# A graph layer on one core: the order of the statistics in the late score steps, denser fills, a later second softmax part and filler products

## The chip, the cores and the metric

The kernel runs on one core of a Trainium2 chip. The metric is device time in microseconds (us), the median of several executions. One further execution was profiled; every row in this document comes from such a profile. PE is TensorE, DVE is VectorE, ACT is ScalarE, POOL is GpSimd, and SP is SyncE, which here only issues DMAs.

## The reference

There are 50,000 nodes with 256 features, 12,500 edges sorted by destination, and 8 heads. What is computed, cut to its core:

```python
h = relu(layernorm(x))                                   # no weights
Q, K, V = h @ Wq, h @ Wk, h @ Wv
scores = einsum('ehd,ehd->eh', Q[dst], K[src]) * SCALE   # per edge and head
attn_max = zeros(n, H).at[dst].max(scores)
w = exp(scores - attn_max[dst])
w = w / (segment_sum(w, dst)[dst] + 1e-8)
out = zeros(n, H, D).at[dst].add(V[src] * w) @ Wo_w + Wo_b
out = layernorm(h + out, ln1_g, ln1_b)
ffn = gelu(out @ ffn_w1 + ffn_b1) @ ffn_w2 + ffn_b2
return x + layernorm(out + ffn, ln2_g, ln2_b)
```

## The kernel before

The program has three stages on the same engines, and each engine's order of work is written out by hand.

**Score stage.** The 98 blocks of 128 edges form 25 groups of four (the last has two). Step s = 0 to 24 does the products of group s and, at the same time, the preparation of later groups. POOL gathers the rows of x for destinations (`a_xd`, side 0) and sources (`a_xs`, side 1), three groups deep. DVE takes their statistics (`bn_stats`, `bn_aggr`, then `a_veps`) and, after ACT's square root, a refined reciprocal root (`inverse_root`, five small instructions that end with `a_nmr`). ACT normalises the rows into `a_hd` and `a_hs` (L316). PE transposes them (L380); ACT copies a high part (L284), and DVE takes the low part (`low_part`, L234). PE then makes Q and K (L358) and V (L366) with three products each, ACT copies K to `a_ksb` (L278), DVE multiplies Q by K in two halves (`products`, L216) and sums per head (`head_sums`, L225).

DVE's order in a step has two forms, chosen by `AHEAD = 12`. In steps before 12: products, low part of side 0, head sums, statistics of side 1 of group s+2, low part of side 1, `inverse_root(s+2)`, statistics of side 0 of group s+3. ACT takes the square root of group s+2 behind the score copy. From step 12 on: statistics of both sides of group s+2, then products, low part of side 0, head sums, `inverse_root(s+2)`, low part of side 1. ACT takes the root early, behind the high part of side 0.

**Fills, scores and the first softmax part.** The table `agg_scratch` (51,200 rows) must hold the bias of the output projection before messages are added to it. SP issues two fills of 1 MB in each of the 25 steps (L131), each from one bias row per partition read eight times. In program order after them, a step's SP work is the wait for the step's score copy, four small stores of scores (L144) and a hop of the softmax. The softmax over destinations is cut into two parts of the edges: part 0 in pieces k = 0 to 9, at the ends of DVE's steps 12 to 22, with its exponentials on ACT at step 15; part 1 in the message stage, in pieces after DVE's groups 1 to 9, with its exponentials on ACT at group 3. Piece 0 reads scores loaded by SP (`load_scores`, L490) after all score stores have landed.

**Message stage.** For each of 25 groups PE spreads the two weight rows over features (`Bs`, L819; `As`, L822), DVE multiplies by V (L896, `c_msg`) and scans (L905, `c_total`), PE adds the bias and multiplies by Wo in plain float32 (L832, L835), ACT copies to `c_rows` (L1057), and POOL scatters the last row of each destination into the table (L1149), after a wait for all fills. PE's order for group s is: `Bs` and `As` of group s+1, then the output product of group s. The first `Bs` and `As` come out of the score stage's last step (`first_products`).

**Node stage.** 98 groups of 512 nodes, from about 470 us to the end: no line of it is touched.

Of the kernel before, what the change touches and what calls it, by code (L numbers as in the profile page):

```python
# [18 lines left out]
N, E, D, H, F = 50000, 12500, 256, 8, 512  # L19
# [16 lines left out]
NB = -(-N // P)  # L36
NFILL = 2 * EG
FR = -(-N // (P * NFILL))
NP = P * NFILL * FR
SKIP = 1 << 17  # L40
G1 = 12
# [11 lines left out]

Programs = namedtuple("Programs", "sync gpsimd vector scalar tensor")
Joints = namedtuple("Joints", "load first_loads constants weights casts first_products")
Kept = namedtuple("Kept", "bias_row cols score spread row_of wo_rows bias_hi bias ones")
Shared = namedtuple("Shared", "ident_done places_free h_done lo_done v_out prod_done s_out filled stored ab_out")


def edge_blocks(g):  # L60
    return min(GT, EB - g * GT)
# [6 lines left out]
def score_stage(nc, kept, sb, sem, banks, ident, shared, softmax, x, ends_cols, wq, wk, wv, wo_b, vt, score_dram, agg_dram):  # L68
# [4 lines left out]
    idx = sb("a_idx", [P, EG * 2 * GT], i32)  # L73
    w_hi = [sb(f"a_w{n}_hi", [P, KD, D], f32r) for n in "qkv"]
    w_lo = [sb(f"a_w{n}_lo", [P, KD, D], f32r) for n in "qkv"]
    bias_row, cols, score = kept.bias_row, kept.cols, kept.score
    stats = sb("a_stats", [P, 4, 2, GT, 6])
    mv = sb("a_mv", [P, 4, 2, GT, 2])
    veps = sb("a_veps", [P, 4, 2, GT])
# [27 lines left out]
        sem("a_std_done"), sem("a_guess_done"), sem("a_square_done"), sem("a_slope_done"))  # L107
    cols_done = sem("a_cols_done")
    WARM, IDLE = 88, 18
    FIRST, AHEAD = -2, 12  # L110

    def there(g):
        return 0 <= g < EG
# [2 lines left out]
    def programs(messages):  # L116

        def sync(sp):
            sp.dma_start(idx[:], ends_cols).then_inc(idx_in, 16)
            for raw, w in zip(w_raw, (wq, wk, wv)):  # L120
                sp.dma_start(raw, w.rearrange("(k p) n -> p k n", p=P)).then_inc(w_in, 16)
            sp.dma_start(bias_row[:], wo_b.broadcast_to([P, D])).then_inc(bias_in, 16)
            sp.wait_ge(bias_in, 16)
            for side in range(2):
                sp.wait_ge(gathered[side][0], 16 * GT)
            table = agg_dram.rearrange("(n p r) d -> n p r d", n=NFILL, p=P)
            for s in range(EG):
                if s == EG - 2:
                    messages.first_loads(sp)
                for n in range(2 * s, 2 * s + 2):  # L130
                    sp.dma_start(table[n], bias_row[:].rearrange("p (r d) -> p r d", r=1)  # L131
                                 .broadcast_to([P, FR, D])).then_inc(filled, 16)
                if s == 1:
                    softmax.load(sp)
                    messages.load(sp)
                if s == 5:
                    softmax.hop_flags(sp)
                if s == G1:
                    for r in range(2):
                        sp.wait_ge(stored[r], 16 * GT * ((G1 + 1 - r) // 2))  # L140
                    softmax.load_scores(sp, 0)
                sp.wait_ge(s_out, s + 1)
                for j in range(edge_blocks(s)):
                    sp.dma_start(score_dram[:, bass.ds(s * GR + j * P, P)], score[s % 2][j * H:(j + 1) * H, :])\  # L144
                      .then_inc(stored[s % 2], 16)
                for k in softmax.DURING_SCORES.get(s, ()):
                    softmax.hop(sp, 0, k)
# [119 lines left out]
        def scalar(act):  # L267
            act.wait_ge(shared.ident_done, 2)
            nc.scalar.activation(square[:, 3], ident[:, 0:2 * GT].rearrange("p (s j) -> p s j", j=GT), ACT.Sqrt)
            act.wait_ge(w_split, 3)  # L270

            def key_copy(s, c):
                if there(s) and 2 * c < edge_blocks(s):
                    at = slice(2 * c, 2 * c + 2)
                    act.wait_ge(k_done, 2 * s + c + 1)
                    if s >= 1:
                        act.wait_ge(prod_done, 2 * s + c - 1)
                    nc.scalar.copy(ksb[:, at, :], K[:, at, :]).then_inc(k_out, 1)  # L278

            def high_part(g, side):  # L280
                if there(g):
                    act.wait_ge(t_done[side], g + 1)
                    for c in range(KD):
                        nc.scalar.copy(ht_hi[side][:, c, 0:edge_blocks(g) * P], T[:, c, 0:edge_blocks(g) * P]).then_inc(hi_done[side], 1)  # L284

            def value_copies(s):
                if there(s):
                    for c in range(KD):
                        act.wait_ge(v_done, KD * s + c + 1)
                        w = edge_blocks(s) * P  # L290
                        nc.scalar.copy(vt[:, c, bass.ds(s * GR, w)], V[c][:, 0:w]).then_inc(v_out, 1)

            def root(g):
                if there(g):
                    act.wait_ge(veps_done, g + 1)
                    nc.scalar.activation(std[:, g % 4], veps[:, g % 4], ACT.Sqrt).then_inc(std_done, 1)

            def score_copy(s):
                if there(s):
                    act.wait_ge(s_done, s + 1)  # L300
                    if s >= 2:
                        act.wait_ge(stored[s % 2], 16 * GT * (s // 2))
                    nh = edge_blocks(s) * H
                    nc.scalar.mul(score[s % 2][0:nh, :], S[0:nh, 0:P], SCALE).then_inc(s_out, 1)

            def normalise(g, side, rows):
                if there(g):
                    r = g % 4
                    if 0 in rows:
                        act.wait_ge(nmr_done, g + 1)  # L310
                        act.wait_ge(gathered[side][g % XG], 16 * (GT * (g // XG) + edge_blocks(g)))
                        if g >= 1:
                            act.wait_ge(t_done[side], g)
                    rows = [j for j in rows if j < edge_blocks(g)]
                    for j in rows:
                        ins = nc.scalar.activation(h[side][:, j, :], xg[side][g % XG][:, j, :], ACT.Relu,  # L316
                                                   bias=nmr[:, r, side, j:j + 1], scale=rstd[:, r, side, j:j + 1])
                    if edge_blocks(g) - 1 in rows:
                        ins.then_inc(h_done[side], 1)

            for s in range(FIRST, EG):
                key_copy(s, 0)
                normalise(s + 1, 1, (2, 3))
                key_copy(s, 1)
                high_part(s + 1, 0)
                if s >= AHEAD:
                    root(s + 2)
                if s == 10:
                    act.wait_ge(shared.places_free, 3)
                if s == EG - 1:  # L330
                    messages.casts(act, 0)
                value_copies(s)
                high_part(s + 1, 1)
                score_copy(s)
                if s < AHEAD:
                    root(s + 2)
                if s == EG - 1:
                    messages.casts(act, 1)
                normalise(s + 2, 0, (0, 1, 2, 3))
                normalise(s + 2, 1, (0, 1))  # L340
                if s == softmax.EXP_DURING_SCORES:
                    softmax.scalar(act, 0)
# [79 lines left out]
class Softmax:  # L422

    DURING_SCORES = {12: (0,), 13: (1,), 14: (2,), 16: (3,), 17: (4,), 18: (5,), 19: (6,), 20: (7,), 21: (8,), 22: (9,)}
    EXP_DURING_SCORES = 15
    DURING_MESSAGES = {1: (0,), 2: (1,), 3: (2,), 4: (3,), 5: (4,), 6: (5,), 7: (6, 7), 8: (8,), 9: (9,)}
    EXP_DURING_MESSAGES = 3

    def __init__(self, nc, kept, sem, shared, dst_windows, score_dram, ab_dram, dst):
        self.nc, self.shared = nc, shared  # L430
# [156 lines left out]
def message_node_stage(nc, kept, sb, sem, banks, ident, shared, softmax, vt, dst_cols, next_cols, wo, wo_b, ab_dram, agg_dram,  # L587
# [137 lines left out]
    def weights(dve):  # L725
# [17 lines left out]
        dve.wait_ge(prep, 7)  # L743
        nc.vector.tensor_copy(bias_raw[:, 0:1], ident[0:2, 0:1]).then_inc(shared.places_free, 2)

    def first_products(pe):
        pe.wait_ge(prep, 7)
        pe.wait_ge(cast_done, 1)
# [62 lines left out]
    def tensor(pe):  # L811
        for s in range(EG):
            g = s + 1
            if g < EG:
                w = edge_blocks(g) * P
                pe.wait_ge(cast_done, g + 1)
                pe.wait_ge(msg_done, KD * g)
                for c in range(KD):
                    nc.tensor.matmul(Bs[:, c, 0:w], spread[0][:, c, :], ab[g % 4][:, 0:w], start=True, stop=True).then_inc(b_done, 1)  # L819
                pe.wait_ge(total_done, KD * g)  # L820
                for c in range(KD):
                    nc.tensor.matmul(As[:, c, 0:w], spread[1][:, c, :], ab[g % 4][:, 0:w], start=True, stop=True).then_inc(a_done, 1)  # L822
            r = s % 2
            pe.wait_ge(total_done, KD * s + KD)
            if s == 0:
                pe.wait_ge(shared.v_out, KD * EG)
            elif s == 1:
                pe.wait_ge(shared.s_out, EG)
            else:
                pe.wait_ge(rows_done, s - 1)  # L830
            for j in range(edge_blocks(s)):
                nc.tensor.matmul(Y[r][:, j, :], ones[:], bias[:], start=(j % 2 == 0), stop=False, skip_group_check=True)  # L832
# [309 lines left out]

    def gpsimd(pool):
        pool.wait_ge(index_done, 1)
        pool.wait_ge(shared.filled, 16 * NFILL)
        for g in range(EG):
            pool.wait_ge(rows_done, g + 1)
            for j in range(edge_blocks(g)):
# [59 lines left out]
def program(nc, x, ends_cols, dst_row_cols, next_cols, dst_windows, wq, wk, wv, wo, wo_b, g1, b1, fb2, g2, b2,  # L1208
            g1_col, b1_col, fb1_col, w1, w2, out):
    with ExitStack() as ctx:  # L1210
# [7 lines left out]
        def sem(name):  # L1218
# [7 lines left out]
                        sem("a_filled"), [sem(f"a_stored{r}") for r in range(2)], sem("b_ab_out"))  # L1226
        windows = vt[:].rearrange("p k e -> p (k e)")[:, 24 * GT * D:24 * GT * D + SE + 2].bitcast(i32)
        softmax = Softmax(nc, kept, sem, shared, dst_windows, score_dram, ab_dram, windows)
        small = Kept(kept("a_bias_row", [P, D]), [kept(f"a_cols{r}", [P, GT * H]) for r in range(2)],
                     [kept(f"a_score{r}", [GT * H, P]) for r in range(2)],  # L1230
                     [kept(f"c_spread_{n}", [4 * H, KD, P], f32r) for n in "ba"], kept("c_row_of", [P, EG * GT], i32),
                     kept("c_wo", [P, KD, D]), kept("c_bias_hi", [2, D], f32r), kept("c_bias", [2, D], f32r),
# [86 lines left out]
```

## Time and profile before

| | us |
|---|---|
| median of 3 runs | 1683.19 (1682.65 to 1686.85) |
| the profiled execution's own time | 1682.11 |
| its span in the trace | 1680.2 |
| score stage, to the last head sums | 0 to about 311 |
| message stage | about 311 to 467 |
| node stage | about 467 to 1680 |

The span runs from the first to the last instruction; 1.9 us lie outside of it. The mean granted TensorE clock is 0.988 of full speed. Busy shares of the span are PE 97%, DVE 90%, ACT 77%, POOL 75%; a share is an average over three stages with different limits, so the stages have to be read apart.

### The profile page before, as it was taken

How to read it: one execution, taken by the hardware profiler on the slowest of the kernel's cores; microseconds unless marked ns; L12 is line 12 of the kernel's file. 1: busy time of each engine (PE TensorE's matmuls, PEld its weight loads, DVE VectorE, ACT ScalarE, POOL GpSimd, SP SyncE). 2: the span in 40 equal slices, each digit the busy share in tenths (PEclk: the TensorE clock that was granted, in tenths of full speed). 3: DMA queues.
4: the chain of work that ended last, by engine and by line, in shares of the span. 5: the costliest groups of instructions: out<-in, count | busy, mean ns of one | idle time of the engine just before them, and what ended most of it. 6: DMA issues, size and time to landing. Idle time of an engine off the chain costs nothing.

```text
span 1680.2 us, 31203 instructions
## 1 busy us (share of the span) xinstructions
PE 1621.8 (97%) x10497; PEld 1451.3 (86%) x10497; DVE 1511.3 (90%) x4621; ACT 1289.9 (77%) x2370; POOL 1267.6 (75%) x1282
## 2 busy tenths in 40 slices
PE   6999999899979999999999999999999999999997
PEld 6878889777769989898989898999999999989897
DVE  4787899687739999999999999999999999999997
ACT  3676788332448888888888888888888888888884
POOL 7766663166768888888888888888888888888883
PEclk9999999899989999999999999999999999999999
DMA  5887888544357777777777777777777777777762
GB/s 168 283 274 245 278 290 274 157 152 146 123 104 164 170 177 170 182 169 180 172 177 175 177 175 176 174 176 174 173 176 172 177 172 177 169 180 168 178 130 70
DMA packets 132355, 303.39 MB, mean 181 GB/s; under 512 B 15422, under 2 KB 71710, under 8 KB 132196
## 3 DMA queue, kind: packets, MB, share of 16 engines
q0 software_dynamic: 42336, 138.54, 40.4%
q1 hardware_dynamic: 89860, 162.86, 29.2%
q8 instruction: 84, 1.38, 0.3%
q14 instruction: 75, 0.61, 0.1%
HBM read 134.09 MB, written 118.53 MB: 150 GB/s over the span
## 4 chain that ended last, share of the span: by engine, by line
PE 78%; DVE 9%; ACT 4%; DMA 3%; issue 3%; POOL 2%; SPq 1%; POOLq 0%; DVEq 0%; ACTq 0%
PE banks L882 33%; PE banks L871 33%; PE banks L857 5%; PE banks L358 3%; PE banks L835 2%; ACT a_hs L316 2%; DVE a_stats L180 1%; ACT a_hd L316 1%; PE banks L366 1%; PE banks L380 1%; POOL agg_scratch L1149 1%; DVE a_htd_lo L234 1%; DVE a_hts_lo L234 1%; DVE c_total L905 1%; DMA b_lane<-score_scratch 1%
## 5 line engine op out<-in xcount | busy, mean ns | idle before, releaser
L882 PE MATMUL banks<-d_w_hi,d_act_hi 128*128 128x256 f32 x1564 | 454.5, 291 | 0.0
L882 PE MATMUL banks<-d_w_hi,d_act_lo 128*128 128x256 f32 x1564 | 437.0, 279 | 0.0
L882 PE MATMUL banks<-d_w_lo,d_act_hi 128*128 128x256 f32 x1564 | 436.3, 279 | 0.0
L1086 ACT ACTIVATE vt<-vt,d_zx_nmr,d_zx_rstd 128x256 f32<-128x256 f32 x391 | 223.1, 595 | 141.0 <-POOL d_zx_nmr L1201 141.0
L871 PE MATMUL banks<-d_zt_hi,d_w_hi 128*128 128x512 f32 (+1 forms) x784 | 310.9, 397 | 1.5 <-DVE d_zt_lo L979 1.4
L871 PE MATMUL banks<-d_zt_lo,d_w_hi 128*128 128x512 f32 (+1 forms) x784 | 310.8, 396 | 0.0
L871 PE MATMUL banks<-d_zt_hi,d_w_lo 128*128 128x512 f32 (+1 forms) x784 | 310.7, 396 | 0.0
L882 PEld LDWEIGHTS banks<-d_w_hi,d_act_lo 128*128 128x128 f32 x1564 | 294.8, 189 | 0.0
L882 PEld LDWEIGHTS banks<-d_w_hi,d_act_hi 128*128 128x128 f32 x1564 | 294.7, 188 | 0.0
L882 PEld LDWEIGHTS banks<-d_w_lo,d_act_hi 128*128 128x128 f32 x1564 | 294.3, 188 | 0.0
L1183 POOL TENSOR_TENSOR vt<-vt,d_g_row 128x1024 f32<-128x1024 f32 x98 | 287.1, 2930 | 3.6 <-ACT vt L1086 3.6
L972 DVE TENSOR_TENSOR d_act_lo<-banks,d_act_hi 128x512 fp32r<-128x512 f32 x392 | 264.3, 675 | 18.2 <-ACT d_act_hi L1113 8.8
L1107 ACT ACTIVATE banks<-banks,d_fb_col 128x512 f32<-128x512 f32 x392 | 258.5, 660 | 19.2 <-PE banks L871 7.6
L1185 POOL TENSOR_TENSOR vt<-vt,d_res_row 128x1024 f32<-128x1024 f32 x98 | 234.8, 2396 | 7.7
L1113 ACT ACTIVATE d_act_hi<-banks 128x512 fp32r<-128x512 f32 x392 | 233.3, 595 | 9.3
L1098 ACT ACTIVATE vt<-vt,d_zx_nmr,d_zx_rstd 128x256 f32<-128x256 f32 x375 | 203.0, 591 | 0.0
L871 PEld LDWEIGHTS banks<-d_zt_hi,d_w_lo 128*128 128x128 f32 x784 | 147.9, 189 | 35.3
L871 PEld LDWEIGHTS banks<-d_zt_hi,d_w_hi 128*128 128x128 f32 x784 | 147.9, 189 | 33.3 <-DVE d_zt_lo L979 1.8
L991 DVE SCALAR_TENSOR_TENSOR banks<-banks,d_y_mv,d_g_row 128x256 f32<-128x256 f32 x391 | 171.8, 485 | 3.5
L871 PEld LDWEIGHTS banks<-d_zt_lo,d_w_hi 128*128 128x128 f32 x784 | 148.0, 189 | 31.0
L1149 POOL DMA_INDIRECT agg_scratch<-c_rows,c_row_of x98 | 98.9, 1009 | 96.3 <-ACT c_rows L1057 67.5
L1004 DVE SCALAR_TENSOR_TENSOR vt<-banks,d_y_rstd,vt 128x256 f32<-128x256 f32 x391 | 169.2, 474 | 0.1
(173 smaller groups left out, 3636.2 us busy)
## 6 DMA issues: line engine op xcount, KB each, us to landing
agg_scratch<-a_bias_row SPq DMA_DIRECT2D x50, 1024.0 KB
vt<-in_x SPq DMA_DIRECT2D x97, 512.0 KB, 4.3
vt<-agg_scratch POOLq DMA_DIRECT2D x97, 512.0 KB, 5.5
vt<-vt POOLq DMA_DIRECT2D x97, 512.0 KB, 7.4
out<-vt SPq DMA_DIRECT2D x97, 512.0 KB, 2.9
a_xd<-in_x,a_idx POOLq DMA_INDIRECT x98
a_xs<-in_x,a_idx POOLq DMA_INDIRECT x98
score_scratch<-a_score SPq DMA_DIRECT2D x98, 4.0 KB
```

The costliest lines, as they stand in the source:

```text
L871: ins = nc.tensor.matmul(FF[:, turn % FB, 0:w_n], w[:, k, c * P:(c + 1) * P], a[:, k, 0:w_n], start=(k == 0 and p == 0), stop=(k == KD - 1 ...
L882: ins = nc.tensor.matmul(Y[s % 2][:, j, :], a[:, c, j * P:(j + 1) * P], w[:, c, :], start=False, stop=(c == KF - 1 and w is w2_lo), skip_g ...
L972: nc.vector.tensor_tensor(act_lo[:, c, 0:w_n], FF[:, (KF * s + c) % FB, 0:w_n], act_hi[:, c, 0:w_n].bitcast(f32), ALU.subtract).then_inc(g ...
L991: nc.vector.scalar_tensor_tensor(Y[yr][:, j, :], Y[yr][:, j, :], y_mv[:, yr, j, 0:1], g2_row[:], ALU.subtract, ALU.mult).then_inc(centred, 1)
L1004: ins = nc.vector.scalar_tensor_tensor(o[yr][:, j, :], Y[yr][:, j, :], y_rstd[:, yr, j:j + 1], xt[y % XR][:, j, :], ALU.mult, ALU.add)
L1086: ins = nc.scalar.activation(zn[gz % 2][:, j, :], z[gz % ZR][:, j, :], ACT.Identity, bias=zx_nmr[:, at % NR, 0, j:j + 1], scale=zx_rstd[:, ...
L1098: ins = nc.scalar.activation(z[gx % ZR][:, j, :], xt[gx % XR][:, j, :], ACT.Relu, bias=zx_nmr[:, at % NR, 1, j:j + 1], scale=zx_rstd[:, at ...
L1107: nc.scalar.activation(bank, bank, ACT.Gelu, bias=fb1_col[:, c:c + 1]).then_inc(gelu_done, 1)
L1113: nc.scalar.activation(act_hi[:, c, 0:w_n], FF[:, (KF * s + c) % FB, 0:w_n], ACT.Identity).then_inc(ghi_done, 1)
L1149: nc.gpsimd.indirect_dma_start(agg_dram, bass.IndirectOffsetOnAxis(row_of[:, g * GT + j:g * GT + j + 1], 0), rows[g % 4][:, j, :], None, b ...
L1183: nc.gpsimd.tensor_tensor(u[g % 2][:, 0:nb, :], zn[g % 2][:, 0:nb, :], wide(g1_row, nb), ALU.mult).then_inc(scaled, 1)
L1185: nc.gpsimd.tensor_tensor(u[g % 2][:, 0:nb, :], u[g % 2][:, 0:nb, :], wide(res_row, nb), ALU.add).then_inc(u_done, 1)
```

## The change

- `AHEAD` becomes 25: every step uses the first form of DVE's and ACT's order, with the statistics by side and behind the products.
- A fill reads four copies of the bias row per partition (`wide_bias`, in a part of `vt` that is not yet written) and is cut in two of 512 KB. Two or three pairs' worth of fills go out per step, so that all are issued in steps 0 to 19 (before: 0 to 24). ACT waits for all of them at step 21, before it overwrites that part of `vt`.
- The pieces of softmax part 1 move one message group back (0 to 4 after groups 2 to 6, then 5 and 6 after group 7, 7 and 8 after group 8, 9 after group 9), its exponentials to group 4.
- PE gets four filler products before `Bs` of group 1 and six before `As` of group 1, and waits for all copies of V ahead of them rather than before the first output product.

```diff
+FW = 4
+FILLED_BY = 20
...
+    wide_bias = vt[:].rearrange("p k e -> p (k e)")[:, 23 * GT * D:24 * GT * D].rearrange("p (r d) -> p r d", d=D)
...
-    FIRST, AHEAD = -2, 12
+    FIRST, AHEAD = -2, EG
...
-            sp.dma_start(bias_row[:], wo_b.broadcast_to([P, D])).then_inc(bias_in, 16)
+            sp.dma_start(wide_bias, wo_b.rearrange("o (r d) -> o r d", r=1).broadcast_to([P, FW, D])).then_inc(bias_in, 16)
...
-                for n in range(2 * s, 2 * s + 2):
-                    sp.dma_start(table[n], bias_row[:].rearrange("p (r d) -> p r d", r=1)
-                                 .broadcast_to([P, FR, D])).then_inc(filled, 16)
+                if s < FILLED_BY:
+                    for n in range(NFILL * s // FILLED_BY, NFILL * (s + 1) // FILLED_BY):
+                        for half in range(FR // FW):
+                            sp.dma_start(table[n][:, half * FW:(half + 1) * FW, :], wide_bias).then_inc(filled, 16)
...
+                if s == FILLED_BY + 1:
+                    act.wait_ge(filled, 16 * NFILL * (FR // FW))
...
-    DURING_MESSAGES = {1: (0,), 2: (1,), 3: (2,), 4: (3,), 5: (4,), 6: (5,), 7: (6, 7), 8: (8,), 9: (9,)}
-    EXP_DURING_MESSAGES = 3
+    DURING_MESSAGES = {2: (0,), 3: (1,), 4: (2,), 5: (3,), 6: (4,), 7: (5, 6), 8: (7, 8), 9: (9,)}
+    EXP_DURING_MESSAGES = 4
...
+    def fillers(pe, times):
+
+        for n in range(times):
+            nc.tensor.matmul(Y[1][:, 0:2, :], spread[0][:, 0, :], ab[0][:], start=True, stop=True, skip_group_check=True)
...
+                if s == 0:
+                    pe.wait_ge(shared.v_out, KD * EG)
+                    fillers(pe, 4)
                 pe.wait_ge(cast_done, g + 1)
                 pe.wait_ge(msg_done, KD * g)
...
+                if s == 0:
+                    fillers(pe, 6)
                 pe.wait_ge(total_done, KD * g)
...
-            if s == 0:
-                pe.wait_ge(shared.v_out, KD * EG)
-            elif s == 1:
+            if s == 1:
                 pe.wait_ge(shared.s_out, EG)
...
-        pool.wait_ge(shared.filled, 16 * NFILL)
+        pool.wait_ge(shared.filled, 16 * NFILL * (FR // FW))
```

## Rows read from the trace of the kernel before

**Rows 1.** Busy time by stretch: steps 1-11, steps 12-22, first message groups.
```profile
core 0: us, PE busy (x) PEld busy (x) DVE busy (x) ACT busy (x) POOL busy (x), PEclk, DMA share, GB/s
50.95:185.69 134.74, 123.01 (x851) 107.69 (x850) 107.06 (x348) 91.99 (x199) 87.66 (x93) 1.00 0.83 270
185.69:302.61 116.92, 114.36 (x838) 105.44 (x837) 106.37 (x322) 95.29 (x200) 62.31 (x66) 1.00 0.83 270
...
310.84:338.92 28.08, 23.69 (x84) 17.53 (x82) 18.86 (x28) 5.93 (x9) 7.92 (x8) 0.82 0.56 172
```

**Rows 2.** Chain of waits over one early step (start us, us, what).
```profile
136.72 0.69 DVE a_prod L216
...
139.73 1.31 DVE a_stats L180 x4
...
141.79 1.19 DVE a_hts_lo L234 x2
...
143.73 0.18 DVE a_nmr L206
...
144.93 1.08 ACT a_hd L316 x2
...
148.97 0.69 DVE a_prod L216
```

**Rows 3.** Chain of waits over one late step.
```profile
243.97 5.75 PE banks L358 x48
...
254.37 0.72 PE banks L358 x6
```

**Rows 4.** Who waited for whom, 126 to 175 us (total us, times, longest).
```profile
DVE a_prod L216 <- ACT a_ksb L278: 12.2, 8, 2.3
POOL a_xd L160 <- ACT a_hd L316: 10.0, 4, 2.6
```

**Rows 5.** DVE in order of time: the longest softmax piece of part 0.
```profile
212.28 0.14 DVE L540 COPY b_top_of<-b_top_col 128x1 f32<-128x1 f32 x1
...
214.32 1.40 DVE L180 BATCH_NORM_STATS2 a_stats<-a_xd 128x6 f32<-128x256 f32 x4
```

**Rows 6.** ACT in order of time: the exponentials of part 0.
```profile
225.59 1.28 ACT L584 ACT_TABLE_LOAD   x1
226.89 0.53 ACT L584 ACTIVATE b_lane<-b_lane 128x384 f32<-128x384 f32 x1
...
227.84 0.56 ACT L278 COPY a_ksb<-banks 128x512 f32<-128x512 f32 x1
```

**Rows 7.** DMA queues (packets, MB, share of 16 engines): 60-170 us, then 600-1600 us.
```profile
q1 hardware_dynamic: 19709, 19.17, 53.2%
q0 software_dynamic: 3648, 9.97, 28.4%
...
q1 hardware_dynamic: 23852, 86.70, 25.6%
```

**Rows 8.** SP's issues around the last score stores.
```profile
308.85 5.25 SPq L144 DMA_DIRECT2D score_scratch<-a_score  x4
...
322.26 0.64 SPq L490 DMA_DIRECT2D b_lane<-score_scratch  x1
```

**Rows 9.** PE in order of time: output products of message groups 0 to 2.
```profile
315.84 6.73 PE L835 MATMUL banks<-c_wo,c_total 128*128 128x256 f32 x16
...
324.10 3.72 PE L835 MATMUL banks<-c_wo,c_total 128*128 128x256 f32 x16
...
332.00 5.41 PE L835 MATMUL banks<-c_wo,c_total 128*128 128x256 f32 x16
```

**Rows 10.** DVE in order of time, message stage (in brackets: idle before, releaser).
```profile
326.26 0.99 DVE L525 TENSOR_TENSOR_SCAN b_local<-b_cont,b_lane 128x400 f32<-128x400 f32 x1 [8.35 <-DMA b_lane<-score_scratch]
...
346.10 0.16 DVE L547 TENSOR_TENSOR b_row_keep<-b_drop,b_all_flags 8x16 f32<-8x16 f32 x1 [4.51 <-ACT b_drop L584]
...
365.03 1.29 DVE L896 TENSOR_TENSOR c_msg<-banks,vt 128x512 f32<-128x512 f32 x2
...
368.60 0.55 DVE L567 TENSOR_TENSOR b_fall<-b_keep,b_sum_of 128x400 f32<-128x400 f32 x1
```

**Rows 11.** Groups of instructions by line: the reciprocals of the softmax.
```profile
L565 DVE RECIPROCAL b_local<-b_sum_of 128x192 f32<-128x192 f32 (+1 forms) x4 | 5.5, 1366 | 0.0
```

More of the change, by code:

```diff
@@ L55 @@
 Joints = namedtuple("Joints", "load first_loads constants weights casts first_products")
-Kept = namedtuple("Kept", "bias_row cols score spread row_of wo_rows bias_hi bias ones")
+Kept = namedtuple("Kept", "cols score spread row_of wo_rows bias_hi bias ones")
 Shared = namedtuple("Shared", "ident_done places_free h_done lo_done v_out prod_done s_out filled stored ab_out")
@@ L75, in score_stage @@
     w_lo = [sb(f"a_w{n}_lo", [P, KD, D], f32r) for n in "qkv"]
-    bias_row, cols, score = kept.bias_row, kept.cols, kept.score
+    cols, score = kept.cols, kept.score
+    wide_bias = vt[:].rearrange("p k e -> p (k e)")[:, 23 * GT * D:24 * GT * D].rearrange("p (r d) -> p r d", d=D)
     stats = sb("a_stats", [P, 4, 2, GT, 6])
@@ L824, in tensor @@
             pe.wait_ge(total_done, KD * s + KD)
-            if s == 0:
-                pe.wait_ge(shared.v_out, KD * EG)
-            elif s == 1:
+            if s == 1:
                 pe.wait_ge(shared.s_out, EG)
-            else:
+            elif s >= 2:
                 pe.wait_ge(rows_done, s - 1)
@@ L1228, in program @@
         softmax = Softmax(nc, kept, sem, shared, dst_windows, score_dram, ab_dram, windows)
-        small = Kept(kept("a_bias_row", [P, D]), [kept(f"a_cols{r}", [P, GT * H]) for r in range(2)],
+        small = Kept([kept(f"a_cols{r}", [P, GT * H]) for r in range(2)],
                      [kept(f"a_score{r}", [GT * H, P]) for r in range(2)],
```

## The prediction, made before the result was known

> **What bounds the kernel now.** I read the table of stretches first, then the chain of waits over one step of each form, then who waits for whom, and last SP, PE and DVE in order of time around the border of the score and message stages.
>
> The stretches are cut at the second Q-by-K product of a step (L216), which returns once per step. Steps 1 to 11 take 134.74 us for 11 rounds, 12.25 us each; steps 12 to 22 take 116.92 us, 10.63 us each [rows 1]. Both stretches move data at the same rate (270 GB/s, DMA share 0.83), so the fills' traffic does not tell them apart. PE is busy 123.0 of 134.7 us in the first and 114.4 of 116.9 us in the second.
>
> The chain says why. In an early step it never touches PE or a DMA: it runs on DVE from the product at 136.72 through low part, head sums, statistics (139.73), aggregation, the other low part (141.79) and the inverse root to `a_nmr` (143.73), and then on ACT through the normalisation (144.93) and the two copies of K, back to the same product at 148.97 [rows 2]. That is a closed loop of 12.25 us, about 7.2 on DVE and 5.0 on ACT; each engine works while the other waits. DVE's waits confirm it: before the eight products of four steps it stood 12.2 us, all for ACT's copy of K, 2.3 and 0.8 us per step [rows 4]. In a late step the chain is PE alone: Q and K start at 243.97 and again at 254.37, 10.4 us later [rows 3]. The form of DVE's order decides: with the statistics first, they run while DVE would otherwise wait for K, and the loop becomes shorter than PE's own work.
>
> At the border of the stages the front of the message stage loses time. SP's four small stores of step 23, right behind two fills, took 5.25 us to issue, the load of the scores for part 1 could only go at 322.26 [rows 8], and DVE stood 8.35 us for it [rows 10]. PE's clock fell to the lower level, 1.2 instead of 2.4 GHz, for part of it (granted mean 0.82 [rows 1]): it had stood idle between its first spread products, and the 16 output products of group 0 took 6.73 us, those of group 2 5.41 us, where those of group 1, at full clock, took 3.72 [rows 9].
>
> **The order in all steps.** Up to the second product of step 12, at 185.69, both kernels have the same order. From there to the second product of step 23 are 11 rounds. Ten stay whole: 10 x 12.25 = 122.5. In the last, group 24 has two blocks instead of four, which halves the statistics (1.31, so 0.66 off), the aggregation (0.3 off) and both normalisations on the loop (about 0.98 and 1.0 off): 9.3. The softmax pieces stand at the end of DVE's step, just ahead of its wait for K; the longest, 212.28 to 214.32, is 2.04 us [rows 5] and fits in the 2.3 us of waiting [rows 4], so I cost all pieces at nothing. If that cover were gone, each would cost what it lasts. The exponentials are different: they stand on ACT between two links of the loop, and cost 227.84 - 225.59 = 2.25, say 2.3 us, once [rows 6]. The reload of the square-root table afterwards hides behind the low part or costs up to 0.45. The sum is 122.5 + 9.3 + 2.3 = 134.1 us against 116.9 [rows 1]: **+17.2**, bounds +16.5 and +18.5.
>
> The page "ScalarE: Activation LUTs" of the Trainium skill, under "What ACT_TABLE_LOAD costs", counts a drain of about 1.38 us beside a load of 1.28 us. The trace agrees on the load but has the next activation 1.30 us after its start [rows 6]; with the page's total twice the change would cost up to 2.8 us more.
>
> What follows step 23 (the half group, the copies, the first spread products) has the same order as before and moves as it stands. One thing shifts: the last piece of part 0 now ends about 1.7 us later within its step, since the statistics stand ahead of it, and its four stores and the load of the first weights come later too. Before, ACT had about 1 us of slack there, so I add **+0.5** (0 to 1).
>
> **The fills.** 25% more bytes go out per step of 12.25 us. I take the cost of a fill from its packets: 19709 packets of about 1 KB took 53.2% of 16 engines over 110 us, or 47.5 ns each; the node stage's packets of 3.6 KB took 25.6% over 1000 us, 172 ns each [rows 7]. Per byte that is the same within 3%, so larger packets buy nothing. The share rises from 53 to about 53.2 x 1.25 x 0.97 = 65%, with the gathers' 28.4% to 93%: full, but not over. POOL still has up to 2.6 us of waiting per step [rows 4]. I cost this at nothing, up to +6 if it spills over.
>
> A rule speaks against it: the page "DMA: Bandwidth & Descriptors" of the Trainium skill, under "Queues, rings and completion order", says that an engine serves its queues in turn, one packet each. A gather packet now waits for a fill packet of four times the bytes. By the durations of [rows 7] a gather packet takes 137 ns, so it would get 137 / (137 + 190) = 42% of an engine while fills queue, more than the 28% that it uses; by the rule too, the sum stays.
>
> After step 19 SP's queue is free of fills. The last score stores go at once, the load for part 1 with them, and it is needed one group later: the 8.35 us of [rows 10] vanish as a wait.
>
> **Fillers and the front of the message stage.** From the end of group 0's output products (322.57) to that of group 1 (327.82) is 5.25 us, PE's pitch at full clock. Against it the front loses 3.0 on group 0 (6.73 against 3.72) and, to the end of group 2 at 337.41, 9.59 - 5.25 = 4.3 [rows 9]: together 7.3. The ten fillers are about 2.8 us of PE time (a pair of the same shape takes 0.57 at full clock), in gaps of about 2.1 us, so group 0 starts 0.5 us later. If they hold the clock and the load is in time, the gain is 7.3 - 0.5 = **-6.8**. At the least, with the clock still falling in groups 0 and 2 (3.0 and 1.7 us), 2 remain; at the most, if the fillers fit into the gaps, 7.3.
>
> **The later second part.** The wait for the exponentials (4.51 us [rows 10]) keeps its form one group later: DVE still runs ahead, ACT still comes to them behind a group's copy. Two pairs of pieces now follow each other: a group takes DVE 368.60 - 365.03 = 3.6 us [rows 10], pieces 7 and 8 a reciprocal of 1.37 [rows 11] and three passes of 0.55, 3.1 together, and 6.7 exceeds PE's 5.25. With pieces 5 and 6 ahead of them I get a stall of about **+1.1** (0 to 2). Piece 9 stays after group 9, and the wait of group 12 for its result stays, **+0.3**.
>
> **Sum.** +17.2 + 0.5 - 6.8 + 1.1 + 0.3 = **+12.3** us. On the profiled execution's 1682.1 that is 1694.4; the median of the runs is 1.1 above that execution, so I forecast **1695**. Smaller than 0.3% (5 us) the difference could not be told from none.
>
> **The rivals.**
> - *Front and tail of the message stage both heal.* If the fillers and the shift also took the wait for the exponentials (about 4.9 with its slow clock) and group 12's (about 6.2, my estimate), the stage would give 7.3 + 11 = 18 and balance the score stage: 1682 to 1684, no change. Against it: both waits are between the same instructions as before.
> - *The late steps keep PE's pace (the other side).* If the 12.25 us came from something of the early stretch and not from the order, 11 rounds would stay at 10.63 and only the message stage's 5.4 would count: about 1677.5, faster. The point that decides is the round: under about 10.7 us the change is faster by over 0.3%. For it: only steps 1 to 11 were ever seen in this form. Against it: the same DMA rate in both stretches, and a chain with no DMA in it.
> - *The DMAs spill over.* At 93% mean, steps with three fills' worth of bytes ask for more than the engines move; gathers or hops come late and DVE waits, as it does not now: +6, 1701.
> - *The pieces do not hide.* If DVE's pieces add to the loop after all, ten of them at the 1.37 us of a reciprocal [rows 11]: +14, 1709. Against it: the 2.3 us of waiting just behind them [rows 4].
>
> **Chances.** Forecast 0.72; spill 0.09; pieces 0.04; no change by healing 0.08; PE's pace 0.07. Slower 0.85, same 0.08, faster 0.07. The forecast's own bounds are 16.5 + 0 - 7.3 + 0 + 0.3 = +9.5 and 18.5 + 1 - 2 + 2 + 0.3 = +19.8, so about 1693 to 1703 with most of it under 1700; to leave out no more than 2 in 10, I reach a little towards the balance: 1688 to 1702.
>
> **What the profile would show.** Right: rounds of 12.2 to 12.3 us between the second products from step 12 to 22, about 14.5 at step 15, a loop without PE in the chain; DMA share above 0.9 until about 275 us, then under 0.4; no wait on the scores in the message stage, output products of group 0 at 3.7 us and a granted clock near 1.0 there; the exponentials' wait of about 4.5 us unchanged. Wrong: a round near 10.6 us in the late steps, or waits of DVE's statistics on `a_xd` or `a_xs`.

## The result, and the profile after

The change makes the kernel slower: 1695.41 us, the median of ten runs (1691.53 to 1698.4), against 1684.58 us for the kernel before in the same job (1681.75 to 1686.85). The ratio is 1.0065, with a 95% interval of 1.0054 to 1.0077. The profiled execution took 1695.01 us with a span of 1693.2 us, 13.0 us more than the 1680.2 us of the one before. In the new file the lines stand 4 to 14 further down: the Q-by-K product is L220, the statistics L184, the output products L849, the part-1 scan L531.

First the table of stretches of the kernel after, cut at the same places as [rows 1]: the second product of steps 1, 12 and 23, and then the first message groups. (The columns are those of [rows 1]: the stretch, its length, busy time of each engine, granted clock, DMA share, GB/s.)

```profile
core 0: us, PE busy (x) PEld busy (x) DVE busy (x) ACT busy (x) POOL busy (x), PEclk, DMA share, GB/s
50.17:184.91 134.74, 123.12 (x851) 107.86 (x850) 105.06 (x334) 91.97 (x199) 88.46 (x94) 1.00 0.89 319
184.91:319.43 134.52, 121.44 (x838) 106.95 (x837) 108.62 (x335) 93.61 (x200) 62.77 (x66) 0.99 0.61 214
327.24:355.25 28.01, 28.01 (x112) 21.75 (x112) 20.76 (x29) 6.30 (x11) 10.70 (x11) 0.88 0.24 66
```

Steps 1 to 11 take the same 134.74 us as before, with 18% more bytes per second. Steps 12 to 22 take 134.52 us where they took 116.92: +17.60 us. PE has the same 838 products in both; its busy time grew by 7 us and DVE's by 2 us, so most of the difference is waiting, not work.

The chain of waits over one of the late steps (start us, us, what) shows who waits for whom:

```profile
260.71 0.69 DVE a_prod L220
...
263.72 1.31 DVE a_stats L184 x4
...
265.78 1.19 DVE a_hts_lo L238 x2
...
267.72 0.18 DVE a_nmr L210
...
268.93 1.08 ACT a_hd L320 x2
...
272.95 0.69 DVE a_prod L220
```

From product to product 12.24 us, and PE, which was the whole chain of a late step [rows 3], is not in it. Link by link these are the durations of an early step before [rows 2].

The rest of the 13.0 us was found by laying the two traces side by side at fixed landmarks (time before, time after, what the interval lost or gained):

| landmark | before | after | change of the interval |
|---|---|---|---|
| second product of step 12 | 185.69 | 184.91 | -0.78 |
| second product of step 23 | 302.61 | 319.43 | +17.60 |
| product of step 24 | 309.29 | 326.07 | -0.04 |
| end of group 0's output products | 322.57 | 339.52 | +0.17 |
| end of group 2's | 337.41 | 350.01 | -4.35 |
| end of group 6's | 363.29 | 377.46 | +1.57 |
| end of group 10's | 384.28 | 398.65 | +0.20 |
| end of group 11's | 395.75 | 408.06 | -2.06 |
| end of the span | 1680.2 | 1693.2 | +0.69 |

PE in order of time at the front of the message stage, for [rows 9]: the fillers (L755) in two lots, the spread products `As` of group 1 (L838), the output products (L849) of groups 0 and 1.

```profile
328.54 1.20 PE L755 MATMUL banks<-c_ab,c_spread_b 32*128 32x512 f32 x4
...
330.05 1.56 PE L755 MATMUL banks<-c_ab,c_spread_b 32*128 32x512 f32 x6
...
331.46 0.86 PE L838 MATMUL banks<-c_ab,c_spread_a 32*128 32x512 f32 x2
...
333.10 6.42 PE L849 MATMUL banks<-c_wo,c_total 128*128 128x256 f32 x16
...
341.04 3.72 PE L849 MATMUL banks<-c_wo,c_total 128*128 128x256 f32 x16
```

Group 0's 16 products take 6.42 us: they ran mostly at the lower clock (granted 0.50 from 332.0 to 338.5 us), though PE was busy for 28.01 of the 28.01 us of the last stretch in the table and the fillers ran just ahead. Groups 1 and 2 both take 3.72 us and follow at PE's own pitch of 5.25 us: from the end of group 0 to that of group 2 it is 10.49 us after and 14.84 before.

DVE in order of time, for [rows 10]: the scan of part 1, and the first instruction behind the exponentials (in brackets idle time before it and its releaser).

```profile
343.62 0.97 DVE L531 TENSOR_TENSOR_SCAN b_local<-b_cont,b_lane 128x400 f32<-128x400 f32 x1
...
363.97 0.16 DVE L553 TENSOR_TENSOR b_row_keep<-b_drop,b_all_flags 8x16 f32<-8x16 f32 x1 [4.10 <-ACT b_drop L590]
```

SP's issues, for [rows 8]: the load of part 1's scores went 4.45 us behind the start of the stores, where before it went 13.41 us behind.

```profile
326.03 3.51 SPq L148 DMA_DIRECT2D score_scratch<-a_score  x6
...
330.48 0.64 SPq L496 DMA_DIRECT2D b_lane<-score_scratch  x1
```

The wait of 8.35 us for the scores is gone; the wait for the exponentials stays, 4.10 us, and behind it PE runs at the lower clock, group 6's products taking 6.03 us.

Finally the DMA queues of the kernel after from 60 to 170 us (packets, MB, share of 16 engines), for the first of [rows 7]:

```profile
q1 hardware_dynamic: 7507, 24.17, 55.3%
q0 software_dynamic: 3697, 10.08, 31.5%
```

### The profile page after: what moved, and what is told of

Read it like the earlier page. It is cut to its first block, busy times and chain, and to the rows that moved or that the text cites. A ratio compares the mean times of both kernels' runs of the same rounds, so it can differ in the third digit from the quotient of the medians.

```text
span 1693.2 us, 31268 instructions
## 1 busy us (share of the span) xinstructions
PE 1629.9 (96%) x10507; PEld 1454.2 (86%) x10507; DVE 1512.1 (89%) x4621; ACT 1288.0 (76%) x2370; POOL 1268.2 (75%) x1282
## 4 chain that ended last, share of the span: by engine, by line
PE 75%; DVE 12%; ACT 7%; issue 3%; POOL 2%; DMA 1%; SPq 0%; POOLq 0%; DVEq 0%; ACTq 0%
PE banks L896 32%; PE banks L885 32%; PE banks L871 5%; ACT a_hs L320 3%; PE banks L849 3%; ACT a_hd L320 2%; DVE a_stats L184 2%; DVE a_hts_lo L238 2%; DVE a_cols L229 1%; DVE a_htd_lo L238 1%; ACT a_ksb L282 1%; POOL agg_scratch L1163 1%; DVE a_prod L220 1%; DVE a_mv L190 1%; DVE c_total L919 1%
```

## The experiments

Two theories of the whole. The forecast's: the order of the late steps costs some 17 us, and the message stage gives some 5 back. Its rivals: the long rounds come from the denser fills, or the gain comes from other parts than I named. All ratios are to the kernel before in the same job, with their 95% intervals. A gain or loss in us is the ratio's, times the median of the kernel before; it differs by up to 0.8 us from the difference of the two medians. No kernel here leaves out any part of the computation.

**The order alone, in the kernel before.**

```
-    FIRST, AHEAD = -2, 12
+    FIRST, AHEAD = -2, EG
```

> The kernel before with the new order in all steps and nothing else. Theory: rounds of steps 12 to 22 at 12.25 us (14.6 with the exponentials), +17.6 us on the kernel before, 1702 us, and the 8 us wait for the scores at the message stage's start is still there. Rival (the order only costs beside the denser fills): less than +9 us.

Measured: 1704.08 against 1684.6 us, ratio 1.0116 (1.0098 to 1.0134), +19.5 us (16.5 to 22.6). Its table of stretches, steps 12 to 22:

```profile
187.97:322.52 134.55, 120.33 (x838) 105.47 (x837) 108.65 (x334) 93.53 (x200) 62.77 (x66) 1.00 0.72 232
```

The order alone gives the whole 134.5 us with the fills of before. Its wait for part 1's scores, on DVE, is even longer than the 8.35 us of [rows 10]:

```profile
347.95 0.99 DVE L525 TENSOR_TENSOR_SCAN b_local<-b_cont,b_lane 128x400 f32<-128x400 f32 x1 [9.84 <-DMA b_lane<-score_scratch]
```

So the order costs 17 to 20 us, and the other parts give some 9 back.

**The order put back, the rest of the change kept.**

```
-    FIRST, AHEAD = -2, EG
+    FIRST, AHEAD = -2, 12
```

> The changed kernel with the old order of DVE and ACT from step 12 on; fills by step 19, shifted softmax and fillers stay. Theory (the order sets the round, 12.25 against 10.63 us): rounds of steps 12 to 22 near 10.6 us again, about 17 us less than the changed kernel, 1678 us, 5 to 6 us below the kernel before. Rival (the denser fills then ask for more than the DMAs move): rounds 12 to 19 near 11.5 us, 1685 us.

Measured: 1675.09 against 1683.69 us, ratio 0.9944 (0.9929 to 0.9959), -9.4 us. Steps 12 to 22 of this kernel:

```profile
184.89:301.26 116.37, 113.95 (x838) 105.50 (x837) 106.50 (x322) 95.41 (x200) 62.58 (x66) 1.00 0.69 248
```

With the denser fills and the old order the rounds are 10.58 us. That the fills lengthen the late rounds is refuted. Both directions agree on the order; the other parts together are worth 9.4 us, more than the 4.9 I gave them (12.3 - 17.2).

**The late form in all steps, in the kernel before.** If the form of the order sets the round, steps 1 to 11 can have the short round too.

```
-    FIRST, AHEAD = -2, 12
+    FIRST, AHEAD = -2, 1
```

> The kernel before with the statistics-first order from step 1 instead of from step 12. Theory (the order alone makes the 12.25 us): steps 1 to 11 fall to PE's 10.5 us, 11 x 1.7 = 18 us less, 1666 us. Rival (the gathers are not there in time when statistics come first in the stretch of the fills, 300 GB/s wanted and POOL's eight gathers of a group taking 10.0 us): DVE waits for gathered rows, rounds of 11.5 us or more, 1676 us or no gain.

Measured: 1669.72 us, ratio 0.991 (0.9893 to 0.9928), -15.2 us. Its steps 1 to 11 in the table of stretches:

```profile
53.63:169.74 116.11, 113.88 (x843) 105.92 (x841) 105.35 (x334) 94.05 (x198) 86.19 (x91) 1.00 0.92 304
```

DVE's first scan of softmax part 0:

```profile
179.03 0.96 DVE L525 TENSOR_TENSOR_SCAN b_local<-b_cont,b_lane 128x384 f32<-128x384 f32 x1 [3.50 <-DMA b_lane<-score_scratch]
```

The early rounds fall from 12.25 to 10.56 us, 18.6 us over eleven. Some of it comes back: at step 12 DVE waits 3.50 us, as the scores of the first half are now asked for sooner than they arrive, and steps 12 to 22 take 121.36 us where they took 116.92. The time is 3.7 us above the expected 1666.

**The late form in all steps, the rest of the change kept.** The same edit on the kernel after (AHEAD from EG to 1). Here fills and gathers together are at their densest.

> The changed kernel with the statistics-first order from step 1 on. Theory: all rounds near 10.5 us, 35 us less than the changed kernel, 1660 us. Rival (the fills by step 19 now want 346 GB/s in all of those steps): SP's fills run late, rounds of 11 to 12 us, 1670 to 1680 us.

Measured: 1660.15 us, ratio 0.9856 (0.9839 to 0.9872), -24.3 us; it beats both kernels and is the best version found. Steps 1 to 11 in its table of stretches:

```profile
50.07:167.88 117.81, 114.29 (x843) 105.90 (x841) 105.03 (x335) 94.07 (x198) 88.35 (x94) 1.00 0.98 355
```

Two waits of DVE for DMAs, for gathered rows in the first of these rounds and for the load of the scores at step 12:

```profile
59.66 1.41 DVE L184 BATCH_NORM_STATS2 a_stats<-a_xs 128x6 f32<-128x256 f32 x4 [3.15 <-DMA a_xs<-in_x,a_idx]
...
178.23 0.96 DVE L531 TENSOR_TENSOR_SCAN b_local<-b_cont,b_lane 128x384 f32<-128x384 f32 x1 [4.56 <-DMA b_lane<-score_scratch]
```

The rounds are 10.71 us where the kernel before with the same order has 10.56, 1.7 us more over eleven. All of that lies in the first of the eleven, 12.26 against 9.79 us, with the wait of 3.15 us for gathered rows; its first step began earlier, at 50.07 against 53.63 us. The other ten take 105.55 against 106.32 us. So at a DMA share of 0.98 the denser fills do not lengthen the rounds that follow. The trace is that of this kernel's longest execution, 1666.78 us; the other three took 1659.30 to 1660.94.

**No fillers.** Both calls of `fillers` taken out of the kernel after.

```
-                    fillers(pe, 4)
...
-                if s == 0:
-                    fillers(pe, 6)
```

> The changed kernel without the ten filler products. Theory now (the changed kernel's output products of group 0 still took 6.4 us with PE never idle, so the fillers do not hold the clock): the same products at 6 to 7 us, starting about 1 us earlier, 0 to 1 us less, 1695 us. Rival (the forecast's, the fillers hold the clock in most executions and the profiled one was an exception): 2 to 3 us more, 1698 us.

Measured: 1696.09 us, ratio 1.0069 (1.0056 to 1.0083), beside 1.0065 (1.0054 to 1.0077) with them. The expectation of 1695 us holds: the fillers are worth nothing that can be measured. PE in order of time, group 0's output products:

```profile
335.24 6.08 PE L846 MATMUL banks<-c_wo,c_total 128*128 128x256 f32 x16
```

From the first spread product to the end of these products it takes 12.2 us, as it does with the fillers (327.24 to 339.52, 12.3) and in the kernel before (310.23 to 322.57, 12.3).

**Fillers that use the whole array.** If the clock fell because the fillers use only 32 of the 128 rows, wider ones would hold it.

```
-            nc.tensor.matmul(Y[1][:, 0:2, :], spread[0][:, 0, :], ab[0][:], start=True, stop=True, skip_group_check=True)
+            nc.tensor.matmul(Y[1][:, 0, :], ident[:], wo_rows[:, 0, :], start=True, stop=True, skip_group_check=True)
...
-                    fillers(pe, 4)
+                    fillers(pe, 5)
...
-                    fillers(pe, 6)
+                    fillers(pe, 7)
```

> The changed kernel with twelve plain float32 fillers of 128x128 by 128x256 in place of the ten of 32 rows, each about 0.23 us, together 2.8 us as before. If it is the width of the products that lets the clock fall: output products of group 0 at 3.7 us, granted clock near 1.0 there, about 2.5 us less, 1692.5 us. If not, the products stay at 6 to 7 us and the time at 1695 us.

Measured: 1693.33 us, ratio 1.0058 (1.0045 to 1.0072), which overlaps with the kernel after. PE in order of time:

```profile
329.86 4.01 PE L755 MATMUL banks<-c_wo,ident 128*128 128x256 f32 x10
...
334.45 3.29 PE L755 MATMUL banks<-c_wo,ident 128*128 128x256 f32 x14
...
338.81 3.72 PE L849 MATMUL banks<-c_wo,c_total 128*128 128x256 f32 x16
```

The stretch from the first spread product to the end of group 0, in the columns of [rows 1]:

```profile
328.65:342.53 13.88, 13.88 (x54) 10.41 (x54) 7.28 (x8) 1.73 (x5) 0.00 (x0) 0.88 0.13 31
```

Group 0 now takes 3.72 us, as expected. But the spell at the lower clock did not go, it came earlier: the granted clock was 0.50 from 330.25 to 333.5 us, under the first lot of fillers (4.01 us for 10 products, against 3.29 for 14 in the second lot), and full again before group 0. PE had stood idle for 1.31 us ahead of its first spread product here, for 0.18 us in the kernel after. The fillers take 7.3 us where the expectation had 2.8, as each runs as two products, and the stretch is 13.9 us long against 12.3. So on group 0 they save 2.7 us and cost more than that ahead of it. The medians do not show this cost: 1693.33 us is 2.1 below the kernel after, within the spread of its executions. And as these fillers differ from the first ones in rows, in type (plain float32) and in length, the run does not tell which of these moved the spell.

**The best version without fillers.** The late form in all steps, and both calls of `fillers` taken out.

> The changed kernel with the statistics-first order from step 1 and without the fillers. Theory (fillers worth nothing, or costing up to 1 us): 1660 us, as with them. Rival (with PE dense up to the last step the fillers do help): 1663 us.

Measured: 1663.26 us, ratio 0.9874 (0.9858 to 0.9891), beside 0.9856 (0.9839 to 0.9872) with fillers. The time is the rival's, 1663 us, but the intervals overlap: a gain of up to 3 us by the fillers is neither shown nor excluded here.

**The fills alone, in the kernel before** (wide row, half fills, done by step 19; the edit is cut to the loop that issues them).

```
-                for n in range(2 * s, 2 * s + 2):
-                    sp.dma_start(table[n], bias_row[:].rearrange("p (r d) -> p r d", r=1)
-                                 .broadcast_to([P, FR, D])).then_inc(filled, 16)
+                if s < FILLED_BY:
+                    for n in range(NFILL * s // FILLED_BY, NFILL * (s + 1) // FILLED_BY):
+                        for half in range(FR // FW):
+                            sp.dma_start(table[n][:, half * FW:(half + 1) * FW, :], wide_bias).then_inc(filled, 16)
```

> The kernel before with the fills' edit alone (four bias rows per partition, all fills issued by step 19); old order, old places of the second softmax part, no fillers. Theory (the fills stood ahead of the last score stores): the 8.35 us wait for the scores goes to 2 us or less, rounds of steps 12 to 22 stay at 10.6 us, the wait's share of the front (about 4 us) is saved, 1679 us. Rival (the later place of the pieces is what hides the load, the queue matters little): a wait of 5 us or more stays, 1682 us or more.

Measured: 1675.29 against 1684.02 us, ratio 0.9948 (0.9935 to 0.9962), -8.8 us, more than the 5 us expected. SP's issues around the border:

```profile
305.64 5.06 SPq L148 DMA_DIRECT2D score_scratch<-a_score  x6
...
311.64 0.63 SPq L496 DMA_DIRECT2D b_lane<-score_scratch  x1
```

DVE's scan behind them:

```profile
315.96 0.97 DVE L531 TENSOR_TENSOR_SCAN b_local<-b_cont,b_lane 128x400 f32<-128x400 f32 x1
```

The load goes 6.0 us behind the first of the stores, and the scan waits for nothing, although part 1 still starts at group 1. The fills alone remove the 8.35 us. Beside SP's queue the landing of the stores counts, for SP loads the scores when all of them have landed. In the kernel before, the last two stores were issued right behind two fills:

```profile
315.43 2.70 SPq L144 DMA_DIRECT2D score_scratch<-a_score  x2
```

The load went 4.13 us after the end of these issues (318.13 to 322.26); here, without fills in these steps, it goes 0.94 us after them (310.70 to 311.64).

**The shift alone, in the kernel before** (part 1 of the softmax one group later; the table of the change's `DURING_MESSAGES`, and `EXP_DURING_MESSAGES` from 3 to 4).

> The kernel before with the pieces of the second softmax part one message group later and nothing else. Theory: the load still lands at the same late time, so a wait of about 3 us remains (8.35 less one group of 5.25), 0 to 2 us saved, 1682 to 1684 us. Rival (the place hides the load): no wait, 4 us saved, 1679 us.

Measured: 1678.97 us, ratio 0.9967 (0.9955 to 0.9979), -5.6 us. SP's load of the scores:

```profile
323.27 0.64 SPq L490 DMA_DIRECT2D b_lane<-score_scratch  x1
```

DVE's scan:

```profile
328.01 0.99 DVE L525 TENSOR_TENSOR_SCAN b_local<-b_cont,b_lane 128x400 f32<-128x400 f32 x1 [1.19 <-DMA b_lane<-score_scratch]
```

The load is as late as before, but the scan comes a group later and waits 1.19 us. The expectation, about 3 us of wait and 1682 us or more, was wrong; the time is the rival's, 1679. So fills and shift remove the same wait: alone 8.8 and 5.6 us, together with the fillers 9.4 (6.9 to 11.9), not 14.4.

**The load ahead of the fills, in the best version.** The wait of 4.56 us at step 12 should go if SP issues the load of part 0's scores ahead of that step's fills.

```
+                if s == G1:
+                    for r in range(2):
+                        sp.wait_ge(stored[r], 16 * GT * ((G1 + 1 - r) // 2))
+                    softmax.load_scores(sp, 0)
                 if s < FILLED_BY:
...
-                if s == G1:
-                    for r in range(2):
-                        sp.wait_ge(stored[r], 16 * GT * ((G1 + 1 - r) // 2))
-                    softmax.load_scores(sp, 0)
```

> The changed kernel with the statistics-first order from step 1, and in step 12 SP loads the scores for softmax part 0 ahead of that step's fills instead of behind them. In the run with the fills ahead DVE stood 4.56 us for these scores. Theory (SP's queue order sets when they land): a wait of at most 1 us, 3 to 4 us less than that run, 1656 to 1657 us. Rival (the DMA engines are full then, share 0.98, and the load lands late from either place): 1660 us.

Measured: 1661.37 us, ratio 0.9869 (0.9854 to 0.9884), no better than 0.9856 (0.9839 to 0.9872). The scan in its trace:

```profile
174.61 0.96 DVE L531 TENSOR_TENSOR_SCAN b_local<-b_cont,b_lane 128x384 f32<-128x384 f32 x1 [0.67 <-DMA b_lane<-score_scratch]
```

The wait fell to 0.67 us, as expected, and the median did not fall: it is near the rival's 1660 us. The traces give one reason for doubt: the best version was profiled in its longest execution (1666.78 us), this kernel in its shortest (1660.11). Between the two traces steps 12 to 22 shrink from 123.55 to 117.13 us and the span from 1664.9 to 1658.3. Whether the best version's other executions had the long wait at all is not shown: the experiment is inconclusive.

## Why the prediction was right where it was, and wrong where it was not

The forecast of 1695 us lies 0.4 from the median of 1695.41. That is closer than its terms deserve, as several were off in both directions, and so it is in part luck. The medians differ by 10.8 us where I forecast 12.3, and the kernel before came out at 1684.58 in this job, not at the 1683.19 that the forecast started from.

- **The order, +17.2 (16.5 to 18.5): confirmed.** The trace shows +17.60; the order alone +19.5 (16.5 to 22.6). The closed loop between DVE and ACT is what the chain shows. The round with the exponentials is 14.57 us against 12.25 + 2.3 = 14.55, the last round 9.76 against 9.3. The pieces of the softmax hid, as costed: the other rounds stayed at 12.25. The rival that the late steps keep PE's pace fell, and the experiment with the late form from step 1 shows the same from the other side: early steps take PE's pace too, 10.56 us, once the form of the order lets them.
- **The table loads.** The trace agrees with the sum by rows and not with that by the rule of "ScalarE: Activation LUTs" in the Trainium skill ("What ACT_TABLE_LOAD costs"). ACT in order of time, steps 15 to 16: the next activation starts 1.29 us behind the start of the load.

```profile
231.93 1.28 ACT L590 ACT_TABLE_LOAD   x1
233.22 0.52 ACT L590 ACTIVATE b_lane<-b_lane 128x384 f32<-128x384 f32 x1
```

- **The fills, 0 on the rounds: right in effect, wrong in a premise.** I wrote that larger packets buy nothing. They do: 24.17 MB took 55.3% of the engines, 2.29% per MB, where 19.17 MB took 53.2%, 2.78% per MB [rows 7], 17% less. So the share in these 110 us was 0.87 and not 0.93, it was 0.84 from 170 to 275 us and not above 0.9, and there was no spill-over. I had taken the price of larger packets from another stage, the 3.6 KB packets of the node stage's loads and stores, at other traffic.
- **"If they hold the clock", -6.8: this step failed.** The front gave 4.2 us (-4.35 + 0.17), and none of it is the fillers'. The sum came of two things, the lost wait for the scores and group 0's clock. The first is in the traces: from the end of group 0 to that of group 2 the time fell from 14.84 to 10.49, 4.35 us of the 4.3 forecast. The second did not come: group 0 took 6.42 us against 6.73, and without the fillers 6.08. My reason for the clock, that PE had stood idle between its first spread products, fell too: in the kernel after PE was busy in all 28.01 us of the stretch, and group 0 still ran mostly at the lower clock. The wide fillers only moved that spell ahead of group 0, at a price of their own. What makes the clock fall there stays open.
- **Who takes the wait for the scores away.** I named both SP's freed queue and the later group. Each alone does it or nearly so (waits of 0 and 1.19 us); the two don't add up.
- **The exponentials, the pair, group 12, the start: mis-sized.** The wait for the exponentials kept its form (4.10 us against 4.51), but its stretch to the end of group 6 lost 1.57 where I gave nothing: PE's clock was low in it from 369.5 to 376.0 us, where in the kernel before it was low from 352.75 to 356.0 (the products behind the wait take 6.03 against 5.41 us). The pair of pieces cost 0.20, not 1.1. The stretch with group 11 gained 2.06 where I had a loss of 0.3 for the wait behind it: that wait is 2.40 us against 3.36, and the clock was low from 403.5 to 406.75 us against 387.0 to 393.5. The start gained 0.78, and +0.5 for the last stores did not show (-0.04). From there to the end of the span +0.69. Together these are -0.4 (1.57 + 0.20 - 2.06 - 0.78 - 0.04 + 0.69) against a forecast of +1.9 (0 + 1.1 + 0.3 + 0.5).
- **The start, costed at nothing.** I took both kernels for the same up to step 12, though the fills change from step 0. The second product of step 1 comes at 50.95, 52.47, 53.13 and 53.63 us in the four kernels with the old fills, and at 49.79 to 51.86 us in the eight with the new ones. DVE's waits for gathered rows up to there add up to 9.6 to 12.7 us in the four and 8.5 to 11.0 us in the eight. This points to a gain of about 2 us by the fills, which no run isolates.
- **What stays open.** The fills alone gain 8.8 us by the runs, while the span of its profiled execution is only 4.7 us shorter than that of the kernel before (1675.5 against 1680.2). Which executions were profiled accounts for most of that gap: 1677.43 us, 2.1 above its median, and 1682.11, 1.9 below the median of 1684.02. Executions of one kernel lie up to 7 us apart (1691.53 to 1698.4) and differ in granted clock (0.992 for a span of 1689.7, 0.988 for 1694.7), so a pair of profiles does not resolve gains of a few us, and neither the table of landmarks nor the terms under 2 us are more than one execution's account.

## What to carry to other kernels

Look for the closed loop before you move work: if two engines take turns on a chain that returns to its own start, the length of the chain is the round, whatever the busiest engine's share says, and work that fits ahead of a wait of that loop can be free (the softmax pieces here) while the same work behind that wait lengthens the round (the statistics, 12.25 against 10.6 us). When two edits remove the same wait, measure each alone, for their gains do not add. And a change of several parts can hold good parts: without its order this one gains 9.4 us, and with the other order in all steps 24.3.

## What the runs showed of the hardware that was not expected

- The granted clock fell to the lower level (1.2 of 2.4 GHz) with PE never idle ahead of the fall: it fell at about 332 us, and PE was busy in all 28.01 us from 327.24 (granted 0.88), first with 32-row products. In the best version PE was busy for 21.00 of 21.00 us (297 to 318 us) at a granted clock of 0.84, and group 0 took 6.41 us. With 128-row fillers in plain float32 the clock fell too, at about 330.25 us, and was full again by 333.75, so that group 0 took 3.72.
- Fills from a row four times as wide took 17% less DMA time per byte (2.29 against 2.78% of the engines per MB in 110 us).
- Of the rule of "DMA: Bandwidth & Descriptors" in the Trainium skill ("Queues, rings and completion order"), that the queues take turns packet by packet, no run here shows the turns themselves. The trace has this beside it: next to the larger packets of the fills the gathers' 10 MB took 31.5% of the engines where they had taken 28.4% [rows 7], and no round became longer for it.
